# Key terms of an attention block: from a product per batch to one summed row, picked per token

### What does this kernel compute?

```python
h = film(rmsnorm(x, norm1_w), cond, film1_w, film1_b)
Q = h @ q_w + q_b; K = h @ k_w + k_b; V = h @ v_w + v_b
scores = einsum('bnd,bmd->bnm', Q, K) * D ** (-0.5)
attn = softmax(scores)
x = x + (einsum('bnm,bmd->bnd', attn, V) @ proj_w + proj_b)
h = film(rmsnorm(x, norm2_w), cond, film2_w, film2_b)
return x + gelu(h @ mlp_w1 + mlp_b1) @ mlp_w2 + mlp_b2
```

### What was edited?

The key terms of a group are split into `key_hi` (ScalarE) and `key_lo` (VectorE), and two products of 512 columns with the ones sum them into the bank of the transposed probabilities, ahead of `v` product 0. Each partition then holds the whole row of 512 sums. VectorE multiplies the four blocks of the row by the identity and sums along the row, so that partition t gets the term of token t (`key_col`); it is added to the row maxima, and enters the exponential through its bias. The scores lose their fifth product. Some lists of semaphores become one semaphore each.

```diff
+            def key_row(n):
+                pe.wait_ge(key_hi_done, n + 1)
+                pe.wait_ge(key_lo_done, n + 1)
+                wait_used(pe, pT_read, n)
+                product(pT, [(ones_r[:], key_hi[:]), (ones_r[:], key_lo[:])], key_row_full)
+
             def scores(n):
                 pe.wait_ge(g_read, GB * n + GB)
-                pe.wait_ge(key_done, KD * n + KD)
                 wait_used(pe, exp_done, GB * n)
                 for b in range(GB):
                     product(score_b[:, b, :],
-                            [(g[:, k, tokens(b)], h[n % 2][:, k, tokens(b)]) for k in range(KD)]
-                            + [(key_bias[n % 2][:, tokens(b)], ones_r[:].bitcast(F32))], scored if b == GB - 1 else None)
+                            [(g[:, k, tokens(b)], h[n % 2][:, k, tokens(b)]) for k in range(KD)],
+                            scored if b == GB - 1 else None)
...
+                key_row(n)
                 v_product(n, 0)
                 scores(n)
                 v_product(n, 1)
                 if n == 11:
                     pe.wait_ge(out_read, GB * n)
+                    pe.wait_ge(bias_done, n + 1)
...
+            def key_high(n):
+                act.wait_ge(key_done, KD * n + KD)
+                wait_used(act, key_row_full, n)
+                nc.scalar.copy(key_hi[:], key_bias[:]).then_inc(key_hi_done, 1)
...
                 keep_g(0, j)
+            key_high(0)
             sum_squares(2)
...
                     keep_g(n + 1, 1)
+                    key_high(n + 1)
...
+            def key_low(n):
+                dve.wait_ge(key_hi_done, n + 1)
+                dve.tensor_tensor(key_lo[:], key_bias[:], key_hi[:].bitcast(F32), ALU.subtract).then_inc(key_lo_done, 1)
+
+            def key_column(n):
+                dve.wait_ge(key_row_full, n + 1)
+                wait_used(dve, pT_full, n)
+                for b in range(GB):
+                    dve.tensor_tensor_reduce(probs[:, b, :], pT[:, tokens(b)], ident[:], 1.0, 0.0, ALU.mult, ALU.add,
+                                             key_col[:, b:b + 1]).then_inc(key_col_done, 1)
+                dve.wait_ge(key_col_done, GB * n + GB)
+                dve.tensor_scalar(key_scaled[:], key_col[:], SCALE, None, ALU.mult).then_inc(key_scaled_done, 1)
...
             key_terms(0)
+            key_low(0)
...
                     add_output(n - 1, 2)
+                    key_low(n)
                     add_output(n - 1, 3)
...
+                key_column(n)
                 dve.wait_ge(scored, n + 1)
                 dve.tensor_reduce(top[:], score_b, AX_X, ALU.max).then_inc(top_done, 1)
                 dve.wait_ge(top_done, n + 1)
-                dve.tensor_scalar(exp_bias[:], top[:], -SCALE, None, ALU.mult).then_inc(bias_done, 1)
+                dve.tensor_tensor(top[:], top[:], key_col[:], ALU.add).then_inc(top_added, 1)
+                dve.wait_ge(top_added, n + 1)
+                dve.wait_ge(key_scaled_done, n + 1)
+                dve.scalar_tensor_tensor(exp_bias[:], top[:], -SCALE, key_scaled[:], ALU.mult,
+                                         ALU.add).then_inc(bias_done, 1)
```

More of the change, by code:

```diff
@@ L149, in cond_block_kernel @@
         bq_bk = keep("bq_bk", [P, 1])
+        key_col, key_scaled = keep("key_col", [P, GB]), keep("key_scaled", [P, GB])
         one_plus = keep("one_plus", [P, 2, KD])
@@ L161, in cond_block_kernel @@
         probs, pT_sb = at(88, "probs", [P, GB, P]), at(90, "pT_sb", [P, TOK])
-        key_bias = [at(92 + 2 * r, f"key_bias{r}", [P, TOK]) for r in range(2)]
+        key_bias, key_lo = at(92, "key_bias", [P, TOK]), at(92, "key_lo", [P, TOK], F32R)
+        key_hi = at(94, "key_hi", [P, TOK], F32R)
         xT_in = [at(kb, f"xT_in{r}", [P, KD, TOK]) for r, kb in enumerate((168, 128, 176))]
@@ L239, in cond_block_kernel @@
         qk_loaded, vp_loaded = sems("qk_loaded", KD), sems("vp_loaded", KD)
-        ident_zero, ident_done, const_done, ones_r_done, warmed = (
-            sem(n) for n in ("ident_zero", "ident_done", "const_done", "ones_r_done", "warmed"))
+        ident_zero, ident_done, const_done, ones_r_done = (
+            sem(n) for n in ("ident_zero", "ident_done", "const_done", "ones_r_done"))
         weights_hi, weights_lo = sem("weights_hi"), sem("weights_lo")
-        prod_full, prod_hi, prod_lo, vp_full = (sems(n, KD) for n in ("prod_full", "prod_hi", "prod_lo", "vp_full"))
+        prod_full, prod_hi, prod_lo, vp_full = (sem(n) for n in ("prod_full", "prod_hi", "prod_lo", "vp_full"))
         vp_hi_done, vp_lo_done = sem("vp_hi_done"), sem("vp_lo_done")
@@ L256, in cond_block_kernel @@
             sem(n) for n in ("x_scaled", "h_done_dve", "h_done_act", "h_hi_done", "h_lo_done", "key_done"))
+        key_hi_done, key_lo_done, key_row_full, key_col_done, key_scaled_done, top_added = (
+            sem(n) for n in ("key_hi_done", "key_lo_done", "key_row_full", "key_col_done", "key_scaled_done", "top_added"))
         g_full, g_read, v_full, v_read, scored, top_done, bias_done, exp_done = (
@@ L317, in load_w_src @@
                 if c == 0:
-                    sp.wait_ge(vp_full[KD - 1], 1)
+                    sp.wait_ge(vp_full, KD)
                 wait_used(sp, w_split, 7 * c)
@@ L405, in _ @@
             load_by_rows(wq_sb, bk_row, wq, 1, wq_loaded)
-            sp.wait_ge(prod_full[KD - 1], 1)
+            sp.wait_ge(prod_full, KD)
             load_xT(1)
@@ L561, in _ @@
                     if n == 0:
-                        pool.wait_ge(vp_full[KD - 1], 1)
+                        pool.wait_ge(vp_full, KD)
                     sum_weights(n)
@@ L598, in weight_product @@
                     if k == KD - 1:
-                        mm.then_inc(full[c], 1)
+                        mm.then_inc(full, 1)
             def g_product(m, j):
@@ L606, in g_product @@
                     for c in range(KD):
-                        pe.wait_ge(prod_lo[c], 1)
+                        pe.wait_ge(prod_lo, c + 1)
                 else:
@@ L711, in _ @@
             for _ in range(WARM_UP):
-                mm = pe.matmul(ps[5][:, 0:P], ident[:], ident[:], start=True, stop=True)
-            mm.then_inc(warmed, 1)
+                pe.matmul(ps[5][:, 0:P], ident[:], ident[:], start=True, stop=True)
             pe.wait_ge(loaded["condT"], 16)
@@ L819, in qk_high @@
             def qk_high(c):
-                act.wait_ge(prod_full[c], 1)
-                nc.scalar.copy(qk_hi[:, c, :], gv[c]).then_inc(prod_hi[c], 1)
+                act.wait_ge(prod_full, c + 1)
+                nc.scalar.copy(qk_hi[:, c, :], gv[c]).then_inc(prod_hi, 1)
             def vp_high(c):
-                act.wait_ge(vp_full[c], 1)
+                act.wait_ge(vp_full, c + 1)
                 nc.scalar.copy(vp_hi[:, c, :], vp_ps[c]).then_inc(vp_hi_done, 1)
@@ L999, in qk_low @@
             def qk_low(c):
-                dve.wait_ge(prod_hi[c], 1)
+                dve.wait_ge(prod_hi, c + 1)
                 dve.tensor_tensor(qk_lo[:, c, :], gv[c], qk_hi[:, c, :].bitcast(F32),
-                                  ALU.subtract).then_inc(prod_lo[c], 1)
+                                  ALU.subtract).then_inc(prod_lo, 1)
             def vp_low(c):
@@ L1044, in key_terms @@
             def key_terms(n):
-                hn_, kb = h[n % 2], key_bias[n % 2]
+                hn_, kb = h[n % 2], key_bias
+                wait_used(dve, key_row_full, n)
                 dve.wait_ge(h_done_act, 2 * n + 2)
```

### What does the profiler show before the change?

One profiled execution on the slowest core, in us unless ns is written; L12 is line 12 of the kernel. 1 busy time (PEld: TensorE's weight loads), 2 busy tenths in 40 slices (PEclk: granted clock), 3 DMA queues, 4 the chain that ended last, 5 costly groups with the idle time before them and its releaser, 6 DMA issues.

```text
span 1769.6 us, 23107 instructions
## 1 busy us (share of the span) xinstructions
PE 1756.6 (99%) x8404; PEld 1478.1 (84%) x8404; DVE 1212.4 (69%) x1573; ACT 880.0 (50%) x1474; POOL 203.9 (12%) x202
## 2 busy tenths in 40 slices
PE   8999999999999999999999999999999999999998
PEld 7788888888888888888888888888888888888887
DVE  5856565454664797588578758857875885885476
ACT  5453545445454555455455545545544554653344
POOL 0677775000000000000000000000000000000000
PEclk9999999999999999999999999999999999999999
DMA  9586867633226768768877876886787687677675
GB/s 336 173 303 233 295 247 266 249 97 116 66 79 214 206 239 278 213 190 277 253 205 245 278 208 203 273 249 197 257 274 202 206 284 242 190 243 243 193 234 193
DMA packets 202303, 395.81 MB, mean 224 GB/s; under 512 B 24144, under 2 KB 28240, under 8 KB 200144
## 3 DMA queue, kind: packets, MB, share of 16 engines
q1 hardware_dynamic: 202192, 394.34, 69.1%
HBM read 331.25 MB, written 62.98 MB: 223 GB/s over the span
## 4 chain that ended last, share of the span: by engine, by line
PE 96%; DMA 2%; DVE 1%; ACT 0%; SPq 0%; POOL 0%; issue 0%; DVEq 0%
PE psum L677 34%; PE psum L697 23%; PE psum L583 14%; PE psum L705 11%; PE psum L647 3%; PE psum L611 3%; PE psum L612 3%; PE psum L616 3%; DMA norm_row<-rs_scratch 1%; DMA x_tok<-x_dram 1%; DMA rs_scratch<-rstd 0%; PE psum L597 0%; PE psum L638 0%; DVE h L1035 0%; ACT x_tok L792 0%; DVE h L1028 0%
## 5 line engine op out<-in xcount | busy, mean ns | idle before, releaser
L677 PE MATMUL psum<-op_hi_P,ring 128*128 128x512 f32 x1792 | 551.9, 389 | 0.0
L697 PE MATMUL psum<-stage_hi,ring 128*128 128x512 f32 x1792 | 442.6, 389 | 0.0
L697 PEld LDWEIGHTS psum<-stage_hi,ring 128*128 128x128 f32 x1792 | 336.4, 188 | 69.8
L677 PEld LDWEIGHTS psum<-op_hi_P,ring 128*128 128x128 f32 x1792 | 336.2, 188 | 69.5
L872 ACT CAST stage_hi<-x 128x1024 fp32r<-128x1024 f32 x224 | 235.4, 1054 | 235.2 <-PE psum L697 223.1
L677 PE MATMUL psum<-op_lo_P,ring 128*128 128x512 f32 x896 | 348.6, 389 | 0.0
L1226 DVE TENSOR_TENSOR stage_lo<-x,stage_hi 128x1024 fp32r<-128x1024 f32 x224 | 273.4, 1223 | 72.4 <-ACT stage_hi L872 72.0
L856 ACT ACTIVATE x<-x,vecs 128x512 f32<-128x512 f32 x192 | 138.0, 723 | 283.9 <-DVE x L1213 283.9
L705 PE MATMUL psum<-stage_lo,ring 128*128 128x512 f32 x896 | 239.5, 389 | 0.0
L677 PEld LDWEIGHTS psum<-op_lo_P,ring 128*128 128x128 f32 x896 | 168.2, 188 | 34.9
L705 PEld LDWEIGHTS psum<-stage_lo,ring 128*128 128x128 f32 x896 | 168.2, 188 | 34.8
(11 more groups left out here) (146 smaller groups left out, 2215.6 us busy)
## 6 DMA issues: line engine op xcount, KB each, us to landing
ring<-wu_scratch SPq DMA_DIRECT2D x448, 256.0 KB, 3.0
ring<-wd_scratch SPq DMA_DIRECT2D x448, 256.0 KB, 2.9
x_tok<-x_dram SPq DMA_DIRECT2D x16, 1024.0 KB, 10.4
xT_in<-xT_dram SPq DMA_DIRECT2D x16, 1024.0 KB, 7.7
x2T_scratch<-xT_in SPq DMA_DIRECT2D x32, 512.0 KB, 3.5
hn<-x2T_scratch SPq DMA_DIRECT2D x32, 512.0 KB, 5.3
xres<-x2T_scratch SPq DMA_DIRECT2D x32, 512.0 KB, 4.9
out_dram<-xres SPq DMA_DIRECT2D x32, 512.0 KB, 4.4
```

The source lines that it names most:

```text
L677: mm = pe.matmul(to, wt, b, start=q in FRESH and t == 0, stop=t == len(steps) - 1, skip_group_check=True)
L697: mm = pe.matmul(bank(q, dt), a[:, dt, part, :], stage_hi[r][:, e, :], start=q in FRESH and ss == 0 and e == 0 and part == 0, stop=False, ...
```

### How fast was the old version?

| what | value |
|---|---|
| time, median of 3 runs | 1770.68 us (1769.92 to 1771.07) |
| the profiled execution's own time | 1771.49 us |
| its span in the trace | 1769.6 us |
| TensorE busy | 1756.6 us (99%) |
| VectorE busy | 1212.4 us (69%) |
| ScalarE busy | 880.0 us (50%) |
| TensorE's share of the chain that ended last | 96% |

### What did the forecast say?

TensorE, busy 99% of the span, was taken to bound the attention groups. From 1770.7 us, less 6.6 saved in 15 groups, plus 2.2 for group 0 and 0.4 for the clock, came 1766.7 us, range 1763.8 to 1769.6.

### Faster or slower?

About level: a run takes 0.41% less time than it did.

| | before | changed |
|---|---|---|
| median | 1770.88 us (6 runs, 1769.92 to 1771.95) | 1763.9 us (6 runs, 1762.28 to 1765.63) |
| ratio to before | | 0.9959, 95% interval 0.9949 to 0.9969 |
| the profiled execution's own time | 1771.49 us | 1765.63 us |
| its span | 1769.6 us | 1763.8 us |
| TensorE busy | 1756.6 us | 1750.1 us |

The kernel became 0.41% faster, 7.0 us between the medians; the interval allows 5.5 to 9.0 us of 1770.9. The profiled execution of the changed kernel was the slowest of its six, and its span is 5.8 us shorter than that of before.

The account below looks back on a forecast made before the run.

Parts of the forecast that it names:

- What TensorE saves: Attention groups: four key products out, two row products in, 0.44 us less a group, 6.6 us in the 15 after the first.
- The new work of VectorE and ScalarE: In the 15 groups after the first: off the path, picks and scaling fitting into VectorE's 7.43 us idle before the row maxima.
- Group 0 was to cost 2.2 us more on VectorE: Ahead of group 0's probabilities: four picks, a scaling and an addition lengthen TensorE's wait by 1.2 to 2.6 us, taken as 2.2.
- 0.4 us for the clock after a longer pause: In group 0: TensorE's longer pause was to cost 0.4 us more through the clock.
- strongest way to the other side: Every group: split, row and pick arrive late, TensorE waits about 1 us before row or transposes; 9 us more, about 1780 us.

### Why was the prediction right in the groups and too high in its sum?

The main cause of the gain is TensorE's work in the steady attention groups: four float32 products of 128 columns went and two fp32r products of 512 columns came, and the difference, 0.44 us in a group, came off the end nearly whole. Three numbers show it. From group 1 to group 15 the changed kernel took 426.50 us and the kernel before 432.62 us, 0.437 us less in each of 14 groups. With one of the two new products left out, the 14 groups took 0.229 us less each, and the kernel 1759.95 us. With the removed product put back beside all the new work, they took 0.891 us more each, and the kernel 1778.92 us, slower than before. The other edits, as the merged semaphores, were not tried alone, but they have no part to play in a steady group: 0.891 less twice 0.229 is 0.433 us, against 0.437 measured.

- **What TensorE saves.** The forecast was 6.6 us in the 15 groups after the first, from the distances between starts. It held: 0.437 us measured a group against 0.44, 6.56 us in 15.
- **The new work of VectorE and ScalarE was to be hidden in the steady groups.** It held. VectorE's idle time ahead of the row maxima shrank from 7.43 to 4.17 us in the groups compared, and TensorE waited for nothing after group 0. A pick took 0.28 us, as estimated (0.3).
- **Group 0 was to cost 2.2 us more on VectorE, and 0.4 us for the clock after a longer pause.** This is the step that failed, a term of the sum sized too high. In the profiled execution the first of its parts measured +0.90 us: the transposes of group 0 began at 72.41 instead of 71.51, and VectorE's way from the first modulation to the division took 15.07 us instead of 14.09. The second, for which the forecast had no row, had the wrong sign: from there to the transposes of group 1 the changed kernel took 0.60 us less, of which 0.44 is the saving of group 1, so 0.16 us were gained. In place of 2.6 us stand 0.74 us, and 6.56 - 0.74 gives the 5.8 us of the traces.
- **The rest of the gain.** The median moved by 7.0 us, to 1763.9 against 1766.7 forecast, the bottom edge of the range. The profiled execution of the changed kernel was the slowest of its six, and two traces of its variants show a cheaper group 0. In the two runs with one row product left out and with the removed product put back, which have the same work of VectorE in group 0, the stretch from its first modulation to the transposes of group 1 took 45.35 us once the product that differs is allowed for, against 46.47 in the changed kernel's own trace and 46.09 before. By these two the stretch is 0.74 us shorter than before; 0.44 of that is the saving of group 1, so group 0 gained 0.3 us instead of costing any, and the gain in all would be 6.9 us. That is an estimate, as no trace is of a median execution.
- **Why that term was too high.** It added up durations as if each new operation lengthened the chain by its own. In group 0 VectorE and GpSimd hold each other up: two new operations on four columns each, the scaling and the addition, cost 0.99 and 1.29 us, more than the 0.7 us that the forecast allowed each, and ended within 0.03 us of the GpSimd operation beside them. But time that the new operations lost there the older ones did not lose again: GpSimd had run out of work at 68.67, and the four bias columns (VectorE's sums over the output weights) followed at 0.69 us each, which before had taken up to 1.76 us. With the key work of group 0 left out they were slow again (up to 1.74 us), and the kernel took 1764.46 us, not 2.6 us less. With GpSimd held back until they were done, the eight modulations took 2.13 instead of 7.63 us and the two small operations 0.17 and 0.16 us, which shows whose company slowed them. The kernel was no faster for it, 1766.1 us: the hold-up passed to the next operations (the lower halves of `h` took 6.18 us instead of 2.49), and what made most of its executions slow stays open. The Trainium skill, in the page SBUF — State Buffer, section "SBUF: two separate sides", calls the pair of ports that VectorE and GpSimd share "an exclusive lock, not a bandwidth split", held for a whole instruction: of a VectorE operation with two inputs in SBUF and a GpSimd operation that reads SBUF, the one that starts first blocks the other. By that rule such an operation waits out its neighbour however small it is, and the trace agrees: the addition, both inputs in SBUF, took 1.29 us on four columns.
- **The wait that was not foreseen.** TensorE reached the row products of group 0 before their second half existed and waited 2.10 us. It cost little, since TensorE had to wait for VectorE later in the group anyway: the later pause fell from 4.17 to 1.80 us. A stretch near the lower clock level (1.2 GHz) followed it, where it was covered: 0.62 granted from 54.5 to 59.0, and full clock behind the transposes, where 0.57 had been granted before.
- **The forecast's strongest way to the other side**, a late split or pick that makes TensorE wait in every group, did not happen: behind the set-up TensorE waited three times in the whole run, all in group 0: 2.1, 1.8 and 0.9 us.

### What carries over to other kernels?

Where one engine is busy all the time and its neighbours have slack, price a change by that engine's start-to-start distances and multiply by the number of rounds; here that was right to a hundredth of a microsecond a group. Compare traces from a landmark behind the set-up: in these six the first modulation of group 0 began anywhere from 54.64 to 57.36 us. In a stretch where VectorE runs beside GpSimd, do not add single durations: see which operation of the one ends with which of the other, and what the other engine will be doing once the first has been delayed. A wait of 2.10 us put ahead of a longer wait on the same engine was nearly free here, and so was the slow clock behind it.

### What was not expected of the hardware?

- An addition on four columns took 1.29 us beside GpSimd and 0.16 us without it, eight times as long, while operations that read PSUM kept their 0.28 and 0.67 us in the same stretch.
- A pause of TensorE is not always followed by the lower clock, and its length did not decide it here. Behind pauses of 4.17, 2.10 and 1.84 us the granted clock fell (0.57, 0.62 and 0.57), but behind one of 1.80 us, and in the run with GpSimd held back behind one of 2.36 us, it stayed at 1.00.
- Executions differ in the set-up, ahead of anything that the change touches in a group. From 34 to 38 us the granted clock was 0.62 in the kernel before and 0.57 in the changed one, and 1.00 in the four other runs, which came to the first modulation of group 0 some 1.8 to 2.7 us earlier. That the clock alone made this difference is not shown.
